# A graph-network kernel: more one-hot buffers, a shorter gather ring, and relation products spread over node groups

## The chip, the cores and the metric

The kernel runs on one core of a Trainium2 chip. The metric is the device time of one execution, in microseconds (us). Five engines work side by side, each with its own queue of instructions: PE multiplies matrices, DVE and ACT work on vectors, POOL here issues the indirect gathers, SP issues plain transfers. They meet only at semaphores. "Wait" below is a semaphore wait in an engine's queue.

## What is computed

The reference runs two graph layers and two feed-forward layers over 2500 nodes of 256 features and 80000 edges. The change touches the first graph layer and the counting of edges that the second one uses:

```python
W = jnp.einsum('rb,bio->rio', comp, basis)          # 8 relations, 4 bases
H = jnp.einsum('ni,rio->nro', x, W)
msg = H[src, etypes]                                # one row per edge
agg = jax.ops.segment_sum(msg, dst, num_segments=2500)
out = agg + x @ loop_weight + bias_param
# dst = sort(int(2500 * uniform ** 2)): low nodes have most edges
```

## The kernel before

**Edges.** The edges are sorted by target node and cut into 625 chunks of 128, one edge a partition. The nodes are cut into 100 groups of 25 (GP), five groups (JT) to a tile of 125 nodes, 20 tiles (NT). A group needs every chunk that holds one of its edges. One chunk used for one group is a *visit*; visits come in pairs (a group with an odd number gets one empty visit more, and none has under four). A chunk that the group before has used last is not gathered again.

**Gather stage (groups 3 to 99).** For each chunk POOL gathers 128 rows of `h_table` (the normalised node features and an identity row) into one slot of `ring` (`indirect_dma_start`, line 499); ACT writes the 128 row numbers into `slots` before it (`fill`, line 1183), and waits there on `used` until the slot's old chunk is done with. The ring has RING = 25 slots. SP passes on each landing as `landed_ok` (line 395). For each visit DVE makes two one-hot matrices (`hots`): `hot_key` (line 805, 128 x 500, bf16), which counts edges by source, and `hot_rel` (line 806, 128 x 100), weighted by the relation's bases. PE multiplies both with the slot (`two_visits`): the key matmul (line 1530) into a bank that counts, the relation matmul (line 1535, two passes) into one that sums. Both one-hot tiles have two buffers, and DVE waits for both on one semaphore, ahead of line 805:

```python
dve.wait_ge(used, n + (u + RING - 1))   # the visit before the last has gone through PE
```

**Per group.** At the start of a group DVE loads the group's limits from `visit` into a register (`value_load` in `hot_lane`), and only then makes the first one-hots; PE has its limits loaded a group ahead (`look_ahead`). After its visits PE turns the sums of the group before (`turn_sums`, line 1550), ACT evicts them into `sumT` (`evict_turned`) and evicts the counts (`evict`), then feeds POOL with the slots of the group three ahead (`feed_most`, AHEAD = 3; `feed_rest`).

**Per tile.** In the second group (lane % 5 == 1) of the next tile PE makes the whole tile's relation products at once (`relations`, 20 matmul instructions of line 1562 and the bias); DVE adds the result to X one group later (`add_sum`), and ACT may fill `sumT` anew only then.

**Loops.** Groups 3 to 9 are written out; the other 90 run in a hardware loop of 6 iterations of 15 written-out groups (BODY_TILES = 3). Within a group the pairs after the first are a small loop.

**Head (groups 0 to 2).** Their many chunks are handled without gathers, in 15 steps of 5 nodes: DVE makes one-hots for a pair of chunks (`head_hots`, lines 773 and 776, two buffer pairs), PE multiplies them (`head_visits`, line 1595), and after each three steps PE forms products of 40 matmul instructions (`head_products`, line 1607).

**Counts.** By the reference's edges (seed 0) the stage has:

| groups | pairs of visits | gathers needed |
|---|---|---|
| 3 to 32 | 149 | 252 |
| 33 to 99 | 182 | 264 |

That is 662 visits and 516 gathers; the head has 65 pairs, 15 of them in its first step. The ring goes round in whole laps, so 525 gathers are issued. Before the head ACT fills slots for the first group alone: all but its last, and at most RING - 1 of them (17 of 18 here).

Of the kernel before, what the change touches and what calls it, by code (L numbers as in the profile page):

```python
# [6 lines left out]
BF16 = mybir.dt.bfloat16  # L7
# [3 lines left out]
ALU = mybir.AluOpType  # L11
# [34 lines left out]
BODY_TILES = 3  # L46
# [4 lines left out]
RING = 25  # L51
# [46 lines left out]
def gnn_ffn_kernel(nc, a, out, h_table, x_table):  # L98

    with ExitStack() as ctx:
# [28 lines left out]
        mid = Area("mid", RING * ROW)  # L130
# [91 lines left out]
        head_hot = strips16[:, 0:4, 2 * STAGE:2 * STAGE + HKEYS]  # L222
        src_hot = strips16[:, 0:4, 2 * STAGE + HKEYS:2 * STAGE + HKEYS + TP]
# [3 lines left out]
        ring16 = mid.anew().take(RING * ROW, P, BF16).rearrange("p (u n) -> p u n", u=RING)  # L227
        rows.anew()
        basis = rows.take((NB + 1) * KD * D).rearrange("p (b k o) -> p b k o", b=NB + 1, k=KD)
        hot_key = rows.take(KEYS, P, BF16).rearrange("p (u n) -> p u n", u=2)  # L230
# [9 lines left out]
        sumT = low.take(KD * (NB + 1) * TP).rearrange("p (k b n) -> p k b n", k=KD, b=NB + 1)  # L240
# [81 lines left out]
        used, key_hot, rel_hot, slot_ok, landed_ok = (sem(n) for n in ("used", "key_hot", "rel_hot", "slot_ok", "landed_ok"))  # L322
# [244 lines left out]
        def _(dve):  # L567
# [200 lines left out]
            def head_hots(h, col):  # L768

                n = dve.snap(made, min_val=0, max_val=NGRP * PAD)  # L770
                at = dve.snap(n % 2 * 2, min_val=0, max_val=2)
# [27 lines left out]
            def hots(g, col, deep):  # L799

                n = dve.snap(made, min_val=0, max_val=NGRP * PAD)
                for u in range(2):
                    c = bass.ds(col + u, 1)
                    dve.wait_ge(used, n + (u + RING - 1))
                    nc.vector.tensor_scalar(hot_key[:, u, :], key_win[:, deep, :], key_of[:, c], None, ALU.is_equal).then_inc(key_hot, 1)  # L805
# [10 lines left out]

            def hot_lane(at, tile, lane, deep):
                g = at + lane
                v = dve.value_load(visit[0:1, bass.ds(g + VOFF, 1)], min_val=VISIT_MIN, max_val=VISIT_MAX)  # L819
# [1052 lines left out]
```

## Time and profile before

| | us |
|---|---|
| median of 3 runs | 1725.92 (1723.19 to 1726.74) |
| the profiled execution | 1727.71 |
| its span | 1726.0 |
| PE busy | 1413.8 (82%) |
| DVE busy | 851.1 (49%) |
| ACT busy | 422.0 (24%) |
| POOL busy | 555.1 (32%) |

Times in the rows below are microseconds from the start of the span. Each says where in the program (L1530 is line 1530), on which engine and on which tiles; a bracket holds how long the engine sat idle before and what ended it. An idle time ended by "issue" ended with nothing that the profile shows. The kernel spends its first 70 us on loads, layer norm and edge columns, is in the head until about 218 us, in the gather stage until about 1000 us, and in the feed-forward and second graph layers after that.

### The profile page before, as it was taken

The numbers are of one execution on the slowest core, as the hardware profiler recorded it, in microseconds if no ns is written. First come the engines' busy times: TensorE is split into PE (matmuls) and PEld (weight loads), VectorE is DVE, ScalarE is ACT, GpSimd is POOL, SyncE is SP. The second block draws the span as 40 slices with busy tenths as digits, with TensorE's granted clock in tenths as the row PEclk, the third lists the DMA queues.
The fourth block names the chain that finished last, engine by engine and source line by source line (L and its number), as shares of the span: only waits on it lengthen the run. The fifth ranks groups of instructions, "written<-read, shape, count | busy, mean of one in ns | idle before, by whom it ended". The sixth has DMA issues, their size and how long they took to land.

```text
span 1726.0 us, 33272 instructions
## 1 busy us (share of the span) xinstructions
PE 1413.8 (82%) x5839; PEld 810.3 (47%) x5840; DVE 851.1 (49%) x2539; ACT 422.0 (24%) x1298; POOL 555.1 (32%) x598
## 2 busy tenths in 40 slices
PE   2778888788788788777878737989599979997998
PEld 1545644444444454444545424657244444445455
DVE  8566466565555455454544447962630150004666
ACT  3311122232223223222333313221100150004433
POOL 3210067777766656455454541000000000000000
PEclk7699999999999999899999968999699999999999
DMA  4400044444444333333233330000000000001000
GB/s 100 123 29 1 0 115 131 130 130 131 131 113 112 101 100 101 87 98 92 80 99 87 85 75 1 0 1 0 29 0 0 0 1 1 0 0 48 12 24 24
DMA packets 41574, 103.25 MB, mean 60 GB/s; under 512 B 10722, under 2 KB 23913, under 8 KB 41469
## 3 DMA queue, kind: packets, MB, share of 16 engines
q0 software_dynamic: 25680, 86.07, 18.1%
q1 hardware_dynamic: 15789, 16.15, 3.3%
q14 instruction: 85, 0.70, 0.1%
q8 instruction: 20, 0.33, 0.1%
HBM read 96.42 MB, written 5.76 MB: 59 GB/s over the span
## 4 chain that ended last, share of the span: by engine, by line
PE 42%; issue 31%; DVE 13%; DVEq 5%; DMA 4%; POOL 2%; ACTq 2%; ACT 1%; POOLq 0%; SPq 0%
PE bank L1535 9%; PE bank L1530 6%; PE bank L1562 5%; DMA mid<-h_table,slots 3%; PE bank L1803 3%; DVE rows L805 3%; PE bank L1595 3%; PE bank L1607 3%; PE bank L1686 2%; DVE rows L806 2%; DVE low L885 2%; DVE low L882 2%; PE bank L1676 2%; DVEq L819 1%; POOL mid L499 1%
## 5 line engine op out<-in xcount | busy, mean ns | idle before, releaser
L499 POOL DMA_INDIRECT mid<-h_table,slots x525 | 505.0, 962 | 449.0 <-ACT slots L1183 347.4
L1535 PE MATMUL bank<-mid,rows 128*100 x1324 | 413.4, 395 | 0.0
L805 DVE TENSOR_SCALAR rows<-rows,low 128x500 bf16<-128x500 uint16 x662 | 240.8, 364 | 289.9 <-PE bank L1535 255.4
L1530 PE MATMUL bank<-rows,mid 128*128 128x500 bf16 x662 | 256.1, 387 | 145.0 <-DVE rows L805 111.8
L1757 PE MATMUL bank<-adj,mid 125*128 (+1 forms) x1200 | 257.4, 376 | 10.4 <-DVE mid L965 9.8
L1535 PEld LDWEIGHTS bank<-mid,rows 128*100 128x100 f32 x1324 | 192.2, 169 | 62.6 <-issue 13.9
L1530 PEld LDWEIGHTS bank<-rows,mid 128*128 x662 | 63.9, 96 | 312.3 <-issue 293.6
L806 DVE SCALAR_TENSOR_TENSOR rows<-node_no,dst_of,low 128x100 f32 (+1 forms) x662 | 209.1, 316 | 0.0
L1757 PEld LDWEIGHTS bank<-adj,mid 125*128 (+1 forms) x1200 | 116.8, 97 | 150.5 <-DVE mid L965 10.1
L1183 ACT ACTIVATE slots<-src_of (+1 forms) x525 | 107.5, 205 | 267.4 <-PE bank L1535 191.7
L482 POOL TENSOR_TENSOR rstd<-veps,half 125x4 f32 (+1 forms) x20 | 20.2, 1011 | 324.7 <-DVE veps L593 324.7
L544 POOL TENSOR_TENSOR bn_rs<-bn_ve,half 128x2 f32<-128x2 f32 x3 | 2.1, 697 | 352.3 <-DVE bn_ve L938 352.3
L1020 DVE COPY rows<-bank 128x500 f32<-128x500 f32 x8 | 5.1, 673 | 211.4 <-PE bank L1757 211.4
L1595 PE MATMUL bank<-adj 128*125 x260 | 71.2, 388 | 28.5 <-DVE adj L776 15.4
L1562 PE MATMUL bank<-rows,low 128*125 128x256 f32 x400 | 92.5, 387 | 2.5 <-ACT low L1224 2.5
L1562 PEld LDWEIGHTS bank<-rows,low 128*125 128x125 f32 x400 | 74.7, 190 | 18.1 <-issue 4.7
L1686 PE MATMUL bank<-mid,low 128*125 128x256 f32 x320 | 71.2, 384 | 2.5 <-ACT low L1304 2.5
L1224 ACT ACTIVATE low<-bank 128x200 f32<-128x200 f32 x97 | 33.1, 341 | 155.7 <-PE bank L1550 154.7
L1676 PE MATMUL bank<-rows,mid 128*128 (+1 forms) x160 | 68.3, 583 | 1.8 <-ACT low L1304 1.1
L1686 PEld LDWEIGHTS bank<-mid,low 128*125 128x125 f32 x320 | 60.5, 190 | 13.9 <-issue 3.3
L1595 PEld LDWEIGHTS bank<-adj 128*125 x260 | 36.2, 144 | 61.1 <-issue 59.0
L1343 ACT ACTIVATE rows<-bank 128x500 f32<-128x500 f32 x12 | 6.2, 588 | 217.2 <-PE bank L1757 217.2
(291 smaller groups left out, 1521.1 us busy)
## 6 DMA issues: line engine op xcount, KB each, us to landing
mid<-h_table,slots POOLq DMA_INDIRECT x525, 2.9
h_table<-adj SPq DMA_DIRECT2D x5, 560.0 KB
X<-in_x SPq DMA_DIRECT2D x5, 448.0 KB
out_dram<-X SPq DMA_DIRECT2D x5, 448.0 KB
mid<-in_L_ffn_w SPq DMA_DIRECT2D x2, 1024.0 KB
rows<-in_L_gnn_basis SPq DMA_DIRECT2D x1, 1024.0 KB
adj<-in_L_ffn_eW SPq DMA_DIRECT2D x1, 512.0 KB
adj<-in_L_ffn_eb SPq DMA_DIRECT2D x1, 500.0 KB
```

The lines of the kernel that those rows point to most:

```text
L499: pool.indirect_dma_start(ring[:, u, :], None, h_table, bass.IndirectOffsetOnAxis(slots[:, u:u + 1], 0)).then_inc(gathered[u], 16)
L805: nc.vector.tensor_scalar(hot_key[:, u, :], key_win[:, deep, :], key_of[:, c], None, ALU.is_equal).then_inc(key_hot, 1)
L806: nc.vector.scalar_tensor_tensor(out=hot_rel[:, u, :].rearrange("p (b n) -> p b n", b=NB), in0=node_no[:, bass.ds(g * GP, GP)].unsqueeze(1 ...
L1183: nc.scalar.activation(slots[:, bass.ds(v % RING, 1)], src_of[:, col], ACT.Copy).then_inc(slot_ok, 1)
L1530: mm(bank[deep][:, 0:KEYS], ring16[:, at, 2 * D:2 * ROW].rearrange("p a n -> p (a n)"), hot_key[:, u, :], start=new and u == 0, stop=True, ...
L1535: mm(bank[3 + deep][0:BW, 0:D], hot_rel[:, u, :], ring[:, at, 0:D].rearrange("p a n -> p (a n)"), start=new and u == 0, stop=True, skip_gr ...
L1562: mm(bank[7][0:TP, 0:D], sumT[:, k, b, :], basis[:, b, k, :], start=(b == 0 and k == 0), stop=False)
L1595: last = mm(bank[2 * (h % 2) + i][0:TP, 0:HK2], w, head_hot[:, bass.ds(at + u, 1), i * HK2:(i + 1) * HK2].rearrange("p a n -> p (a n)"), s ...
L1607: last = mm(bank[4][0:HBW * R, 0:D], count_of[b % 2][:, t, :], rows_out[:, t, 0:D], start=(t == 0), stop=(t == NT - 1))
L1676: last = mm(bank[(m + 2) % 4][:, 0:GN], w1[:, k, m * P:(m + 1) * P], XT[:, k, bass.ds(g * GN, GN)], start=(k == 0), stop=(k == KD - 1))
L1686: last = mm(o, hT[:, m, j * TP:(j + 1) * TP], w2[:, m, :], start=(m == 0), stop=(m == HM - 1))
L1757: last = mm(bank[(5 * f + i) % 8][:, 0:GN], w, v, start=start and part == 0, stop=True, skip_group_check=True)
```

## The change

The one-hot tiles of the keys get four buffers (KBUF) and a semaphore of their own, `key_used`, that PE raises after each key matmul; DVE makes a visit's keys after waiting on that, and waits on `used` only ahead of `hot_rel`, which keeps its two. DVE loads the limits of the next group ahead, as PE did. The head's one-hots get four pairs. The relation products of a tile are spread: one basis' four matmul instructions in each of the next five groups, from two sum buffers in turn, and `add_sum` moves behind a later group's visits. The loop body doubles to 30 groups, so that it runs 3 times. The room for the buffers comes from the ring, which falls from 25 slots to 17. Cut to its core:

```diff
-BODY_TILES = 3
+BODY_TILES = 6
...
-RING = 25
+RING = 17
+KBUF = 4
...
-        head_hot = strips16[:, 0:4, 2 * STAGE:2 * STAGE + HKEYS]
-        src_hot = strips16[:, 0:4, 2 * STAGE + HKEYS:2 * STAGE + HKEYS + TP]
+        head_hot = strips16[:, 0:8, 2 * STAGE:2 * STAGE + HKEYS]
+        src_hot = strips16[:, 0:8, 2 * STAGE + HKEYS:2 * STAGE + HKEYS + TP]
...
+        hot_key = mid.take(KBUF * KEYS // 2, P, BF16).rearrange("p (u n) -> p u n", u=KBUF)
+        sum_b = mid.take(KD * (NB + 1) * TP).rearrange("p (k b n) -> p k b n", k=KD, b=NB + 1)
...
-        sumT = low.take(KD * (NB + 1) * TP).rearrange("p (k b n) -> p k b n", k=KD, b=NB + 1)
+        sums = [low.take(KD * (NB + 1) * TP).rearrange("p (k b n) -> p k b n", k=KD, b=NB + 1), sum_b]
...
-                at = dve.snap(n % 2 * 2, min_val=0, max_val=2)
+                at = dve.snap(n % 4 * 2, min_val=0, max_val=6)
                 dve.wait_ge(head_used, n + 1)
...
+                at = dve.snap((n >> 1) % 2 * 2, min_val=0, max_val=KBUF - 2)
                 for u in range(2):
                     c = bass.ds(col + u, 1)
+                    dve.wait_ge(key_used, n + (u + 1))
+                    nc.vector.tensor_scalar(hot_key[:, bass.ds(at + u, 1), :].rearrange("p a n -> p (a n)"), key_win[:, deep, :],
+                                            key_of[:, c], None, ALU.is_equal).then_inc(key_hot, 1)
                     dve.wait_ge(used, n + (u + RING - 1))
-                    nc.vector.tensor_scalar(hot_key[:, u, :], key_win[:, deep, :], key_of[:, c], None, ALU.is_equal).then_inc(key_hot, 1)
                     nc.vector.scalar_tensor_tensor(
...
+            ahead = dve.alloc_register("ahead")
+
+            def look_ahead(g):
+                dve.reg_mov(ahead, dve.value_load(visit[0:1, bass.ds(g + VOFF, 1)], min_val=VISIT_MIN, max_val=VISIT_MAX))
+
             def hot_lane(at, tile, lane, deep):
                 g = at + lane
-                v = dve.value_load(visit[0:1, bass.ds(g + VOFF, 1)], min_val=VISIT_MIN, max_val=VISIT_MAX)
+                v = dve.snap(ahead, min_val=VISIT_MIN, max_val=VISIT_MAX)
                 first = known(dve, from_reg, v & (FIRSTS - 1), 1, PRE + CH - 4)
                 end = known(dve, to_reg, first + (v >> 13), 5, PRE + CH)
                 dve.wait_ge(win_ok, g + 1)
                 dve.sem_inc(dve_passed, 1)
                 hots(g, first, deep)
-                if lane % JT == 2 and not (isinstance(tile, int) and lane < JT):
-                    add_sum(tile + (lane // JT - 1))
+                look_ahead(g + 1)
                 with dve.Fori(first + 2, end, 2) as c:
                     hots(g, c, deep)
                 nc.vector.tensor_scalar(key_win[:, deep, :], key_win[:, deep, :], float(DEEP * KEYS), None, ALU.add).then_inc(win_ok, 1)
-
+                if lane % JT == 1 and not (isinstance(tile, int) and lane < 2 * JT):
+                    add_sum(tile + (lane // JT - 2))
+
+            look_ahead(FG)
             for lane in range(FG, HEAD):
                 hot_lane(0, 0, lane, lane % DEEP)
             with dve.Fori(0, BODIES) as i:
                 for lane in range(BODY):
                     hot_lane(i * BODY + HEAD, i * BODY_TILES + HEAD_TILES, lane, (HEAD + lane) % DEEP)
+            add_sum(NT - 2)
             add_sum(NT - 1)
...
-            def evict_turned(at, tile, lane):
+            def evict_turned(at, tile, lane, odd=0):
                 g, t, j = at + lane, tile + lane // JT, lane % JT
                 act.wait_ge(z_t, g + 2)
                 act.sem_inc(act_passed, 1)
+                sumT = sums[(lane // JT + odd) % 2]
                 if j == 0:
-                    act.wait_ge(agg_ok, t)
-                    act.sem_inc(act_passed, 1)
+                    if not (isinstance(t, int) and t < 2):
+                        act.wait_ge(agg_ok, t - 1)
+                        act.sem_inc(act_passed, 1)
...
+            pe.sem_inc(key_used, KBUF)
...
-            pe.sem_inc(head_used, 2)
+            pe.sem_inc(head_used, 4)
...
+                key_at = pe.snap((n >> 1) % 2 * 2, min_val=0, max_val=KBUF - 2)
...
-                    mm(bank[deep][:, 0:KEYS], ring16[:, at, 2 * D:2 * ROW].rearrange("p a n -> p (a n)"), hot_key[:, u, :],
-                       start=new and u == 0, stop=True, skip_group_check=True)
+                    mm(bank[deep][:, 0:KEYS], ring16[:, at, 2 * D:2 * ROW].rearrange("p a n -> p (a n)"), hot_key[:, bass.ds(key_at + u, 1), :].rearrange("p a n -> p (a n)"),
+                       start=new and u == 0, stop=True, skip_group_check=True).then_inc(key_used, 1)
...
-            def relations(t):
-
-                pe.wait_ge(zt_ev, t * JT + (JT + 1))
-                if isinstance(t, int) and t == 0:
-                    pe.wait_ge(hs_ev, KD * HBN)
-                pe.wait_ge(xn_ok, t + 2)
-                pe.wait_ge(agg_read, t + 1)
-                for b in range(NB + 1):
-                    for k in range(KD):
-                        mm(bank[7][0:TP, 0:D], sumT[:, k, b, :], basis[:, b, k, :], start=(b == 0 and k == 0), stop=False)
-                mm(bank[7][0:TP, 0:D], ones[0:1, 0:TP], bias_row, start=False, stop=True).then_inc(agg_ok, 1)
+            def relations(t, odd, b):
+
+                if b == 0:
+                    pe.wait_ge(zt_ev, t * JT + (JT + 1))
+                    if isinstance(t, int) and t == 0:
+                        pe.wait_ge(hs_ev, KD * HBN)
+                    pe.wait_ge(xn_ok, t + 2)
+                    pe.wait_ge(agg_read, t + 1)
+                for k in range(KD):
+                    mm(bank[7][0:TP, 0:D], sums[odd][:, k, b, :], basis[:, b, k, :], start=(b == 0 and k == 0), stop=False, skip_group_check=True)
+                if b == NB:
+                    mm(bank[7][0:TP, 0:D], ones[0:1, 0:TP], bias_row, start=False, stop=True, skip_group_check=True).then_inc(agg_ok, 1)
...
-                if lane % JT == 1 and not (head and lane < JT):
-                    relations(tile + (lane // JT - 1))
+                if lane % JT and not (head and lane < JT):
+                    relations(tile + (lane // JT - 1), (lane // JT + 1) % 2, lane % JT - 1)
+                elif lane % JT == 0 and not (head and lane < 2 * JT):
+                    relations(tile + (lane // JT - 2), lane // JT % 2, NB)
...
-            relations(NT - 1)
+            relations(NT - 2, 0, NB)
+            for b in range(NB + 1):
+                relations(NT - 1, 1, b)
```

## Rows read from the trace of the kernel before

**Rows 1.** Page, busy tenths in 40 slices, POOL.
```profile
POOL 3210067777766656455454541000000000000000
```

**Rows 2.** Page, costliest groups: busy us, mean ns, idle before.
```profile
L499 POOL DMA_INDIRECT mid<-h_table,slots x525 | 505.0, 962 | 449.0 <-ACT slots L1183 347.4
...
L805 DVE TENSOR_SCALAR rows<-rows,low 128x500 bf16<-128x500 uint16 x662 | 240.8, 364 | 289.9 <-PE bank L1535 255.4
L1530 PE MATMUL bank<-rows,mid 128*128 128x500 bf16 x662 | 256.1, 387 | 145.0 <-DVE rows L805 111.8
...
L806 DVE SCALAR_TENSOR_TENSOR rows<-node_no,dst_of,low 128x100 f32 (+1 forms) x662 | 209.1, 316 | 0.0
```

**Rows 3.** Timeline of group 57 and the start of 58.
```profile
720.94 0.38 PE L1530 MATMUL bank<-rows,mid 128*128 128x500 bf16 x1
...
721.90 0.35 DVE L805 TENSOR_SCALAR rows<-rows,low 128x500 bf16<-128x500 uint16 x1 [0.76 <-PE bank L1535]
...
722.45 0.38 PE L1530 MATMUL bank<-rows,mid 128*128 128x500 bf16 x1
...
724.04 0.38 PE L1530 MATMUL bank<-rows,mid 128*128 128x500 bf16 x1
...
724.69 0.37 PE L1530 MATMUL bank<-rows,mid 128*128 128x500 bf16 x1
...
725.92 0.35 DVE L805 TENSOR_SCALAR rows<-rows,low 128x500 bf16<-128x500 uint16 x1 [1.04 <-PE bank L1535]
...
726.49 0.38 PE L1530 MATMUL bank<-rows,mid 128*128 128x500 bf16 x1 [0.82 <-DVE rows L805]
...
728.63 0.38 PE L1530 MATMUL bank<-rows,mid 128*128 128x500 bf16 x1 [0.56 <-DVE rows L805]
```

**Rows 4.** Timeline, one tile's relation products and what follows them.
```profile
715.36 4.58 PE L1562 MATMUL bank<-rows,low 128*125 128x256 f32 x20
...
720.49 0.43 PE L1548 MATMUL bank<-ident,rows 125*128 125x125 f32 x2
```

**Rows 5.** Timeline, PE's first visit of a body iteration (group 55).
```profile
702.53 0.60 PE L1530 MATMUL bank<-rows,mid 128*128 128x500 bf16 x1 [4.13 <-DVE rows L805]
```

**Rows 6.** Waits of 215 to 1000 us: total, times, longest.
```profile
DVE rows L805 <- issue: 22.7, 6, 4.3
```

**Rows 7.** Windows of the whole core, the gather stage in two parts.
```profile
270.00:485.00 215.00, 175.92 (x730) 95.82 (x730) 121.52 (x417) 55.54 (x241) 163.23 (x170) 0.99 0.47 131
485.00:997.00 512.00, 411.12 (x1745) 242.00 (x1744) 259.08 (x905) 150.95 (x623) 284.25 (x296) 0.97 0.34 95
```

**Rows 8.** Chain that ended last, 285 to 345 us.
```profile
323.18 2.90 DMA mid<-h_table,slots
...
326.40 0.38 PE bank L1530
```

**Rows 9.** Timeline of POOL, first gather after the head.
```profile
219.15 0.94 POOL L499 DMA_INDIRECT mid<-h_table,slots  x1 [124.68 <-ACT slots L1183]
```

**Rows 10.** Timeline of DVE in the head.
```profile
79.16 0.42 DVE L773 TENSOR_TENSOR adj<-node_no,rows 128x250 uint16 x1
...
80.51 0.42 DVE L773 TENSOR_TENSOR adj<-node_no,rows 128x250 uint16 x1
...
85.01 0.42 DVE L773 TENSOR_TENSOR adj<-node_no,rows 128x250 uint16 x1 [0.37 <-PE bank L1595]
...
86.52 0.42 DVE L773 TENSOR_TENSOR adj<-node_no,rows 128x250 uint16 x1 [0.41 <-PE bank L1595]
```

**Rows 11.** Window of the head with gathers running.
```profile
80.00:90.00 10.00, 6.71 (x27) 3.38 (x26) 7.72 (x22) 0.27 (x2) 7.63 (x8) 1.00 0.43 118
```

**Rows 12.** Timeline of PE, the last turn and the last products.
```profile
990.42 0.39 PE L1550 MATMUL bank<-ident,low 100*128 100x100 f32 x2 [0.79 <-ACT low L1207]
993.31 6.27 PE L1562 MATMUL bank<-rows,low 128*125 128x256 f32 x20 [2.49 <-ACT low L1224]
```

**Rows 13.** Timeline of DVE after the gather stage.
```profile
1015.99 0.48 DVE L841 TENSOR_SCALAR mid<-ones,wr_col 128x128 f32<-128x128 f32 x2 [15.33 <-DMA br_col<-in_L_ffn_br]
```

More of the change, by code:

```diff
@@ L129, in gnn_ffn_kernel @@
         rows = Area("rows", NT * D)
-        mid = Area("mid", RING * ROW)
+        mid = Area("mid", 8000)
         low = Area("low", 5640)
@@ L227, in gnn_ffn_kernel @@
         ring16 = mid.anew().take(RING * ROW, P, BF16).rearrange("p (u n) -> p u n", u=RING)
+        hot_key = mid.take(KBUF * KEYS // 2, P, BF16).rearrange("p (u n) -> p u n", u=KBUF)
+        sum_b = mid.take(KD * (NB + 1) * TP).rearrange("p (k b n) -> p k b n", k=KD, b=NB + 1)
         rows.anew()
         basis = rows.take((NB + 1) * KD * D).rearrange("p (b k o) -> p b k o", b=NB + 1, k=KD)
-        hot_key = rows.take(KEYS, P, BF16).rearrange("p (u n) -> p u n", u=2)
         key_win = rows.take(DEEP * KEYS // 2, P, U16).rearrange("p (i n) -> p i n", i=DEEP)
@@ L320, in gnn_ffn_kernel @@
             "pick_ok", "rel_mm", "rel_ok", "weight_mm", "weight_ok", "diag_made", "ring_ok"))
-        used, key_hot, rel_hot, slot_ok, landed_ok = (sem(n) for n in ("used", "key_hot", "rel_hot", "slot_ok", "landed_ok"))
+        used, key_used, key_hot, rel_hot, slot_ok, landed_ok = (sem(n) for n in ("used", "key_used", "key_hot", "rel_hot", "slot_ok", "landed_ok"))
         gathered = [sem(f"gathered{u}") for u in range(RING)]
@@ L1231, in evictions @@
                 elif lane == 0:
-                    evict_turned(at - JT, tile - 1, JT - 1)
+                    evict_turned(at - JT, tile - 1, JT - 1, 1)
                 else:
@@ L1262, in head_bases @@
                 for k in range(KD):
-                    nc.scalar.activation(sumT[:, k, 0:NB, b * HBW:(b + 1) * HBW],
+                    nc.scalar.activation(sums[0][:, k, 0:NB, b * HBW:(b + 1) * HBW],
                                          bank[5][:, k * QS * NB:k * QS * NB + HBW * NB].rearrange("p (n b) -> p b n", b=NB), ACT.Copy).then_inc(hs_ev, 1)
@@ L1274, in _ @@
                     act.wait_ge(x0_t, 1)
-                    nc.scalar.activation(sumT[:, :, NB, :], bank[6][:, 2 * P:2 * P + KD * TP].rearrange("p (k n) -> p k n", k=KD),
+                    nc.scalar.activation(sums[0][:, :, NB, :], bank[6][:, 2 * P:2 * P + KD * TP].rearrange("p (k n) -> p k n", k=KD),
                                          ACT.Copy).then_inc(xn_ok, 1)
@@ L1288, in _ @@
                     evictions(i * BODY + HEAD, i * BODY_TILES + HEAD_TILES, lane, (HEAD + lane) % DEEP)
-            evict_turned(NGRP - JT, NT - 1, JT - 1)
+            evict_turned(NGRP - JT, NT - 1, JT - 1, 1)
             rest = act.value_load(rounds[0:1, 1:2], min_val=1, max_val=RING)
@@ L1588, in head_visits @@
                 n = pe.snap(summed, min_val=0, max_val=NGRP * PAD)
-                at = pe.snap(n % 2 * 2, min_val=0, max_val=2)
+                at = pe.snap(n % 4 * 2, min_val=0, max_val=6)
                 pe.wait_ge(head_src, n + 1)
```

## The prediction, made before the changed kernel was run

> **What bounds the kernel now.** I read the page's slices first, then its costliest groups, then the gather stage by windows, timeline and chain. The slices show POOL near its ceiling only from 220 to 480 us and lower after [rows 1]. The costliest groups show where PE stands idle: before the key matmul, 145.0 us, of which 111.8 us ended with DVE's keys; and DVE stood idle 289.9 us before those keys, 255.4 us of it for PE [rows 2]. Two engines that wait for each other with time to spare are short of buffers, not of speed.
>
> The stage has two parts with different bounds. In 270 to 485 us POOL makes 170 gathers, one each 1.265 us, though each is busy 0.96 us [rows 2, 7]; it never pauses longer than its own issue. A gather is used 3.2 us after it starts (323.18 to 326.40), 2.90 of it the transfer, and the chain runs through it to PE: the ring is empty [rows 8]. So the first part goes by gathers. In 485 to 997 us POOL makes 296 in 512 us, one each 1.73 us [rows 7]: it has slack, and the second part goes by the exchange between PE and DVE.
>
> That exchange is seen in group 57, the one behind a tile's products, where DVE had time to catch up. Its pairs start at 720.94, 722.45 and 724.04, 1.51 to 1.59 us apart, while within a pair a visit takes 0.65 us (724.04 to 724.69), so 1.30 us a pair if nothing waits [rows 3]. DVE starts the next keys 0.76 us after it fell idle, when PE frees the first visit's buffers, and the matmul follows the keys 0.55 us later (721.90 to 722.45) [rows 3]. At an ordinary group's start PE waits 0.82 us for DVE's first keys (they start 1.04 us late, with the limits' load before them) and 0.56 us for the second pair [rows 3].
>
> **The change, part by part.** *Before the head.* ACT now fills 16 slots for the first group, not 17, and the 18th gather, which started at 219.15 [rows 9], needs the first visit done. I read that as one gather and one visit's turn, 1.27 + 1.1, so +2.4 us on the gather series. After that the ring of 17 binds little: in the gather-bound part POOL is some 3 gathers ahead of PE (3.2 us at 1.265), in the rest at most three groups, 9 to 12 gathers. ACT, which fills earlier than POOL sends, will be held in groups of 12 to 16 visits up to six visits past its eviction, but PE asks for that eviction only at the next group's end, and POOL has filled slots in hand. I take 0 for it.
>
> *Groups 3 to 32.* They need 252 gathers. The 252nd starts at 219.15 + 234 x 1.265 + 2.4 = 517.6, is used 3.2 us later, and 0.65 for its visit, 0.98 for the turn (below) and 1.1 for a part of the products close the group: 523.5. PE could do them sooner: a group of 8 visits costs it 3 x 1.42 + 2.73 = 7.0 us against 6 or 7 gathers, 7.6 to 8.9.
>
> *Groups 33 to 99.* PE's time for a group of p pairs is (p - 1) x c plus the rest. The rest is 0.65, plus 0.98 from the last visit's start to the next group's first without its wait (724.69 to 726.49 less 0.82), plus a fifth of a tile's products, which took 715.36 to 720.49, 5.13 us [rows 3, 4], 1.03, and 0.07 for more entries: 2.73. The cadence c: four key buffers take the keys (0.364 us) out of the exchange, and what stays is `used`, `hot_rel` (0.316 us [rows 2]), PE. Its floor is 1.30 and its ceiling today's 1.55; the extra address registers on PE and DVE keep me from the floor. I take 1.42. With 182 pairs: 115 x 1.42 + 67 x 2.73 = 346.2 us. The gathers of these groups need 264 x 1.265 = 334 us, so PE leads by little and the gathers are a floor just below.
>
> *The limits ahead.* The 0.82 us at a group's start goes: while PE does its part of the products (1.03 us) and the turn, DVE makes the first pair. If that cover were gone, 0.82 us came back in each of 67 groups, 55 us. But the load now stands between first and second pair, about 1 us of DVE's queue; PE has 1.03 + 0.98 + 1.30 us of work meanwhile. It just fits; I allow 0 to 0.56 us a group (today's second wait) and take 5 us in all.
>
> *Spread products.* No matmul is added. `add_sum` waits for products finished a group earlier; queued behind it on DVE are the next group's keys, which have the turn and 1.03 us of products as cover. Nothing is charged.
>
> *Longer body.* DVE's keys were held six times by issue alone, 22.7 us, 3.8 each [rows 6], at the loop's heads; PE then ran its first matmuls at 0.60 us instead of 0.38 [rows 5], the lower of its two clock levels, 1.2 GHz, after an idle 4 us. Two backward jumps stay in groups 33 to 99 (at 40 and 70). I charge 5 us each, 10 us. The one at 25 falls away in the gather-bound part and gives nothing.
>
> So group 99 ends at 523.5 + 346.2 + 5 + 10 = 884.7, and the last turn starts 0.8 later, 885.5, against 990.42 [rows 12]: -104.9.
>
> *Head.* DVE not waiting makes a pair each 1.35 us (79.16 to 80.51); held by PE, each 1.51 (85.01 to 86.52) [rows 10]. The 50 pairs behind their step's first gain 0.16 each, 8 us. After the four products inside the head PE finds two more pairs ready, but its own limits load and DVE's reduction stand there; 1 us. I take -9. Bounds: -3 (a part of the first step alone) and -20 (PE fed at once after each product).
>
> *End.* The next stage starts with DVE's line 841, which waits 15.33 us for POOL's small loads [rows 13], and those queue behind the last gathers. 516 gathers in whole laps of 17 are 527, before 525: two more, +2.5 us. The rest products of tile 18 fall in the 2.49 us that PE waits for ACT there [rows 12].
>
> Sum: -104.9 - 9 + 2.5 = -111.4. The profiled execution took 1727.7 us, so 1616.3; it lies 1.8 above the median, so 1615.
>
> **Two rules of the Trainium skill.** With DVE busy 7.72 of 10 us, eight gathers took POOL 7.63 us, 0.95 each [rows 11], and the mean over all is 0.96 [rows 2]. The Trainium skill's "SBUF - State Buffer", section "Who interferes with whom", has DVE's two-port modes lock GpSimd out of their shared port for a whole instruction, descriptor writing included. By it a denser DVE would stretch the gathers, and the floor of the sum would rise; by the row it does not, and the sum goes by the row. The loop heads' six long waits [rows 6] are jumps of a whole body. "Runtime: NRT & Kernel Launch", section "Instruction fetch mechanics", says that a taken branch to a page no longer held stalls for a fetch; the trace agrees for the long jumps, and what it would make of a longer body is the slower rival below.
>
> **Rivals.** *Both floors* (8%): c = 1.30, no loss at the limits, the jumps half hidden. 115 x 1.30 + 182.9 + 5 = 337 against 334 of gathers: 23 us less, and up to 6 more in the head, 1586 to 1592. For it: PE's 0.65 a visit. *The cadence stays* (17%): PE's own issue, not the keys, makes the 1.55. Then 115 x 0.13 = +15: 1630. For it: the trace never shows PE fed early in a loop at full clock. *The load between the pairs* (14%): 0.5 us in 67 groups, less the 5 taken, +29: 1644. Against it: the 3.3 us of cover. *Gathers slowed by DVE* (6%): 499 gathers 0.07 us longer, from 0.95 to the 1.02 and more that single ones take, +35 on the floor, of which PE's 12 us lead absorbs some: 1640. *The buffers don't help* (4%): `hot_rel` keeps two, and DVE's queue is in order, so the exchange stays as tight. Left are the head, two jumps and 0.82 us in some of the groups: about 1690. *Slower* (3%): code is fetched anew at short jumps as well, or at a page's end in the written-out body of 30 groups. Each costs 3.8 us as at the heads; beyond 29 of them (111 / 3.8) the kernel is slower, and one in each of the 90 groups gives 1615 + 342 = 1957. Against it: 662 visits in loops have six such waits, and the small loops are as long as before. No measurable change: 1%. My own case, 1600 to 1625, has 47%.
>
> **The numbers.** Likeliest 1615. Below lies both floors with the larger head, 1577; above, the load between the pairs with a small head gain, 1650, which also holds the cadence and the gathers. The range 1577 to 1652 leaves out the failed buffers, the slower case, and the tails of the rest, some 15%. A measurement of this kernel tells 0.2%, 3.5 us, from no change; faster 0.94, same 0.02, slower 0.04.
>
> **What would show it.** Right: POOL with one gather each 1.26 us without pause from 221 us (less the head's gain) to about 520, and near it to the end; in groups with 6 visits pairs 1.3 to 1.5 us apart; no 0.82 us wait at group starts; two or three issue waits of 4 us; the idle before line 1530's matmul down from 145 us to under 60. Wrong: waits for keys in the second pair of most groups (the load), idle marked "issue" at each pair (PE's registers), gathers over 1.0 us, ACT's evictions late so that PE waits at line 1550 (the ring), or long issue waits within the body.

## The result

| | median us | range | ratio to before, 95% interval |
|---|---|---|---|
| before | 1726.3 | 1723.2 to 1733.2 | |
| changed | 1702.8 | 1698.9 to 1711.5 | 0.9865 (0.9817 to 0.9913) |

The change makes the kernel faster by 1.35%, 23 us. The prediction said 1615 us, 111 us faster, with a range from 1577 to 1652. The direction was right; the size was off by 88 us, and the result lies 51 us above the top of the range.

**The profile after.** First the page's costliest groups (busy us, mean ns, idle before), which answer to [rows 2]:

```profile
L501 POOL DMA_INDIRECT mid<-h_table,slots x527 | 505.1, 958 | 424.7 <-ACT slots L1196 316.5
L1552 PE MATMUL bank<-mid,rows 128*100 x1324 | 405.8, 388 | 0.0
L808 DVE TENSOR_SCALAR mid<-rows,low 128x500 uint16 x662 | 245.4, 371 | 239.3 <-PE bank L1547 180.6
L1547 PE MATMUL bank<-mid 128*128 x662 | 253.2, 382 | 138.5 <-DVE mid L808 80.9
...
L811 DVE SCALAR_TENSOR_TENSOR rows<-node_no,dst_of,low 128x100 f32 (+1 forms) x662 | 212.6, 321 | 65.1 <-PE bank L1552 58.7
L1547 PEld LDWEIGHTS bank<-mid 128*128 x662 | 63.7, 96 | 329.4 <-issue 322.7
```

PE still stands idle 138.5 us before its key matmul, hardly less than the 145.0 us of before; the prediction had asked for under 60. What ends less of it is DVE (80.9 us against 111.8). The gathers take 958 ns each, as before. Next the windows of the gather stage, which answer to [rows 7]:

```profile
270.00:485.00 215.00, 176.72 (x750) 96.04 (x750) 137.45 (x427) 59.26 (x257) 163.17 (x171) 1.00 0.47 131
485.00:970.00 485.00, 397.21 (x1719) 230.06 (x1718) 275.89 (x887) 148.63 (x614) 279.21 (x293) 0.99 0.36 100
```

In the first part POOL makes 171 gathers in 215 us, one more than before: it is bound by gathers as it was. In the second it makes 293 in 485 us, one each 1.66 us, where the prediction had them near 1.27: POOL has slack, PE does not reach it. The timeline of PE shows why (group 49, six visits, and the first visit of group 50):

```profile
643.18 0.38 PE L1547 MATMUL bank<-mid 128*128 x1
...
643.94 0.38 PE L1547 MATMUL bank<-mid 128*128 x1
...
645.68 0.38 PE L1547 MATMUL bank<-mid 128*128 x1 [0.93 <-SPq L397]
...
646.33 0.37 PE L1547 MATMUL bank<-mid 128*128 x1
...
647.48 0.38 PE L1547 MATMUL bank<-mid 128*128 x1 [0.34 <-DVE mid L808]
...
648.13 0.37 PE L1547 MATMUL bank<-mid 128*128 x1
...
648.77 1.03 PE L1579 MATMUL bank<-rows,low 128*125 128x256 f32 x4
...
649.89 0.38 PE L1547 MATMUL bank<-mid 128*128 x1
```

The wait at the group's start is gone: 648.13 to 649.89 is 1.76 us with 1.03 us of products in it, and no idle is marked. But from a pair's second visit to the next pair's first it takes 1.74 us (643.94 to 645.68) and 1.15 us (646.33 to 647.48). In the kernel before the medians over the groups 33 to 99 were 1.37 and 0.86 us; now they are 1.71 and 1.12. Both kinds of seam between pairs got about 0.3 us longer, where the prediction had made them shorter. The releasers named in these brackets mislead. The keys of the matmul at 647.48 are not those that DVE makes last but the ones before:

```profile
645.92 0.53 DVE L808 TENSOR_SCALAR mid<-rows,low 128x500 uint16 x1 [0.40 <-issue]
...
646.99 0.35 DVE L808 TENSOR_SCALAR mid<-rows,low 128x500 uint16 x1
```

They were finished at 646.45, 1.03 us before their matmul; the row at 646.99 holds the keys of the visit at 648.13. It is so everywhere: over the groups 33 to 99 of the changed kernel's trace the keys of a pair's first visit are done at least 0.25 us before their matmul in all 182 pairs (medians 1.23 us at a group's start, 1.30 in the second pair, 1.40 in the later ones). DVE is not what PE waits for. The end and the body's head, which answer to [rows 12] and [rows 5]:

```profile
964.16 0.39 PE L1567 MATMUL bank<-ident,low 100*128 100x100 f32 x2 [0.79 <-ACT low L1220]
```

```profile
581.20 0.59 PE L1547 MATMUL bank<-mid 128*128 x1 [5.26 <-DVE mid L808]
```

The last turn comes at 964.16 us, 26.3 us before that of [rows 12]; 2 us are lost behind it.

### The profile page after: what moved, and what is told of

Same layout as the page of the kernel before. It is cut to its first block, busy times and chain, and to the rows that moved or that the text cites. A ratio compares the mean times of both kernels' runs of the same rounds, so it can differ in the third digit from the quotient of the medians.

```text
span 1701.8 us, 35416 instructions
## 1 busy us (share of the span) xinstructions
PE 1400.2 (82%) x5839; PEld 799.0 (47%) x5840; DVE 889.0 (52%) x2539; ACT 422.5 (25%) x1300; POOL 555.4 (33%) x600
## 4 chain that ended last, share of the span: by engine, by line
PE 37%; issue 33%; DVE 11%; DMA 8%; POOL 3%; DVEq 3%; ACTq 2%; ACT 2%; POOLq 0%; SPq 0%
DMA mid<-h_table,slots 7%; PE bank L1552 7%; PE bank L1547 6%; PE bank L1825 3%; PE bank L1615 3%; PE bank L1627 3%; DVE mid L808 3%; POOL mid L501 3%; PE bank L1708 3%; PE bank L1579 2%; DVE low L898 2%; DVE low L895 2%; PE bank L1698 2%; DVEq L808 1%; PE bank L1806 1%
## 5 line engine op out<-in xcount | busy, mean ns | idle before, releaser
L1552 PE MATMUL bank<-mid,rows 128*100 x1324 | 405.8, 388 | 0.0
L808 DVE TENSOR_SCALAR mid<-rows,low 128x500 uint16 x662 | 245.4, 371 | 239.3 <-PE bank L1547 180.6
L1547 PE MATMUL bank<-mid 128*128 x662 | 253.2, 382 | 138.5 <-DVE mid L808 80.9
L811 DVE SCALAR_TENSOR_TENSOR rows<-node_no,dst_of,low 128x100 f32 (+1 forms) x662 | 212.6, 321 | 65.1 <-PE bank L1552 58.7
L1547 PEld LDWEIGHTS bank<-mid 128*128 x662 | 63.7, 96 | 329.4 <-issue 322.7
L1552 PEld LDWEIGHTS bank<-mid,rows 128*100 128x100 f32 x1324 | 178.8, 166 | 41.8 <-issue 5.5
L1221 ACT ACTIVATE adj<-bank 125x500 f32 (+1 forms) x97 | 59.0, 609 | 0.0
L1458 PE MATMUL bank<-ident,low 125*128 125x125 f32 x120 | 20.7, 330 | 45.8 <-DVE low L604 43.3
L1806 PE MATMUL bank<-low 128*125 128x256 f32 x160 | 43.5, 406 | 17.8 <-ACT low L1371 17.8
```

Of the source, the lines that this page charges most:

```text
L808: nc.vector.tensor_scalar(hot_key[:, bass.ds(at + u, 1), :].rearrange("p a n -> p (a n)"), key_win[:, deep, :], key_of[:, c], None, ALU.is ...
L811: nc.vector.scalar_tensor_tensor(out=hot_rel[:, u, :].rearrange("p (b n) -> p b n", b=NB), in0=node_no[:, bass.ds(g * GP, GP)].unsqueeze(1 ...
L1221: nc.scalar.activation(AT[:, :, bass.ds(g * GP, GP)], bank[deep][0:TP, 0:KEYS].rearrange("p (s n) -> p s n", n=GP), ACT.Copy, accum_out=ov ...
L1547: mm(bank[deep][:, 0:KEYS], ring16[:, at, 2 * D:2 * ROW].rearrange("p a n -> p (a n)"), hot_key[:, bass.ds(key_at + u, 1), :].rearrange("p ...
L1552: mm(bank[3 + deep][0:BW, 0:D], hot_rel[:, u, :], ring[:, at, 0:D].rearrange("p a n -> p (a n)"), start=new and u == 0, stop=True, skip_gr ...
L1806: mm(o, zs[:, j // 2, k, j % 2 * TP:(j % 2 + 1) * TP], gw[:, 2 * layer + 1, k, :], start=(k == 0), stop=False)
```

## What the queue rows show

A view that the prediction did not read shows what takes the time. It prices the work that an engine's queue does between matmuls: the page of one source line lists that too (PEldq; count: least, median, longest ns, first and last start). The key matmul's line before, PE's limits load before, and the key matmul's line after:

```profile
L1530 PEldq FUSED_REGOPS  x662: 97/102/128, 219.6 to 988.3; - x166
```

```profile
L1566 PEldq FUSED_REGOPS  x99: 167/173/192, 218.6 to 987.2; - x99
L1566 PEldq TENSOR_LOAD <-rows x98: 296/301/318, 218.2 to 986.8; - x98
```

```profile
L1547 PEldq FUSED_REGOPS  x1324: 60/112/166, 212.0 to 961.4; - x190
```

The durations of this line's address instructions sum to 69 us before and 141 us after, 72 us more in PE's queue. That is theory A: the queue's work stands in PE's series. Between the first and second pair PE's own limits load stands too, 0.30 + 0.17 us and two small instructions. The rivals: the exchange with DVE bounds (B), DVE's address work does (D), and DVE's moved load makes the second pair late (L).

## The experiments

Ratios are to the kernel before as it ran beside each (medians of 1725.0 to 1726.9 us), with 95% intervals. "Second pair" and "next pair" are the medians, over the groups 33 to 99, from the last visit of a pair to the first of the second and of a later pair; "start" is from the last visit of a group with lane % 5 of 2 to 4 to the next group's first (in the kernels with whole products none of these lie in it).

| kernel | us | ratio | second pair | next pair | start |
|---|---|---|---|---|---|
| before | 1726.3 | | 1.37 | 0.86 | 1.8 to 2.2 |
| changed | 1702.8 | 0.9865 | 1.71 | 1.12 | 1.8 |
| two_key_buffers | 1638.9 | 0.9485 (0.9467 to 0.9503) | 1.32 | 0.80 | 1.68 |
| load_behind_loop | 1725.5 | 0.9989 (0.9973 to 1.0005) | 1.71 | 1.12 | 2.04 |
| pe_registers_more | 1838.4 | 1.0656 (1.0632 to 1.0680) | 1.98 | 1.37 | 1.9 |
| toggled_key_address | 1747.1 | 1.0113 (1.0095 to 1.0131) | 1.90 | 1.27 | 1.9 |
| two_keys_pe_address | 1706.5 | 0.9876 (0.9845 to 0.9907) | 1.70 | 1.12 | 1.81 |
| two_keys_dve_address | 1651.1 | 0.9563 (0.9536 to 0.9590) | 1.37 | 0.89 | 1.68 |
| before_four_keys | 1793.8 | 1.0382 (1.0352 to 1.0412) | 1.70 | 1.13 | 1.9 to 2.1 |
| two_keys_pe_load_behind | 1647.4 | 0.9544 (0.9529 to 0.9559) | 0.64 | 0.92 | 2.2 |
| two_keys_load_at_start | 1649.7 | 0.9555 (0.9530 to 0.9579) | 1.38 | 0.78 | 1.8 |
| two_keys_one_semaphore | 1652.5 | 0.9566 (0.9549 to 0.9583) | 1.37 | 0.89 | 1.68 |
| two_keys_products_whole | 1684.9 | 0.9750 (0.9733 to 0.9766) | 1.37 | 0.79 | 1.5 |
| before_long_body | 1715.5 | 0.9941 (0.9925 to 0.9957) | 1.37 | 0.88 | 1.8 |
| before_head_four | 1718.3 | 0.9953 (0.9935 to 0.9971) | 1.37 | 0.87 | 1.8 to 2.2 |

**1. Two key buffers at fixed addresses.**

```diff
-KBUF = 4
+KBUF = 2
-                at = dve.snap((n >> 1) % 2 * 2, min_val=0, max_val=KBUF - 2)
-                key_at = pe.snap((n >> 1) % 2 * 2, min_val=0, max_val=KBUF - 2)
...
-                    mm(bank[deep][:, 0:KEYS], ..., hot_key[:, bass.ds(key_at + u, 1), :].rearrange("p a n -> p (a n)"),
+                    mm(bank[deep][:, 0:KEYS], ..., hot_key[:, u, :],
```

> The changed kernel, but with two key buffers at fixed addresses instead of four at an address that PE and DVE work out from a counter; the keys keep a semaphore of their own. Theory A (PE's address registers make the loop's pairs 1.77 us apart instead of 1.53): the pairs fall back to 1.5 us, 182 pairs of groups 33 to 99 by 0.25 are 45 us, so 1655 to 1670 us. Theory B (the exchange with DVE bounds, so fewer buffers cost time): the cadence stays at 1.77 or rises and the time is 1703 to 1730 us.

1638.9 us: half as many buffers, and 64 us less. Its line's page has the one address instruction of before again, and the timeline shows the groups 5.7 to 5.9 us long instead of 6.7:

```profile
L1545 PEldq FUSED_REGOPS  x662: 97/102/128, 211.2 to 893.0; - x166
```

```profile
623.96 0.37 PE L1545 MATMUL bank<-mid 128*128 128x500 bf16 x1
...
624.60 0.37 PE L1545 MATMUL bank<-mid 128*128 128x500 bf16 x1
...
625.86 0.38 PE L1545 MATMUL bank<-mid 128*128 128x500 bf16 x1 [0.45 <-DVE mid L807]
...
626.51 0.37 PE L1545 MATMUL bank<-mid 128*128 128x500 bf16 x1
...
627.29 0.38 PE L1545 MATMUL bank<-mid 128*128 128x500 bf16 x1
```

The next pair comes 0.78 us after the last visit (626.51 to 627.29), not 1.12. Theory B has fallen. The saving is above the 45 us expected, in part because the part bound by gathers gains too: group 33 starts at 514.9 us, against 526.6 in the changed kernel.

**2. More, or other, register work on PE.** The first of the two adds a division, a modulo and an addition ahead of each visit of the changed kernel; the second flips a register once a pair, on PE and DVE, in place of division and modulo.

```diff
+                    pe.reg_add(spare, spare, (n >> (2 + u)) % 2)
```
```diff
-                key_at = pe.snap((n >> 1) % 2 * 2, min_val=0, max_val=KBUF - 2)
+                at_key = pe.snap(key_at, min_val=0, max_val=KBUF - 2)
...
+                pe.reg_alu(key_at, key_at, 2, ALU.bitwise_xor)
```

> The changed kernel with a further division, modulo and addition of registers on PE ahead of each visit, a third of the work of the key address again or more (one or two more register instructions a visit). Theory A (PE's registers stand in the series): the pairs in loops come 0.1 to 0.3 us later, 182 pairs, so 18 to 55 us more, 1721 to 1758 us. Theory B (DVE bounds): PE has time over and the time stays within 5 us, 1698 to 1708 us.

> The changed kernel, four key buffers, but which pair of them is next is held in a register that is flipped by one exclusive-or a pair, on PE and on DVE, in place of a division and a modulo of the counter. If division and modulo are what PE's registers cost, most of the 45 us comes back: 1660 to 1675 us. If each register instruction costs alike, two of about ten register operations a visit go: 1690 to 1700 us. If DVE or the buffers bound, 1698 to 1708 us.

The addition cost 135 us, 0.41 us a pair (331 pairs), against at most 55 us expected; even the visits within a pair went from 0.65 to about 0.87 us apart. So theory A's place is right: PE's queue has little time over anywhere. In the trace PE's queue executes 566 instructions more, and the durations of all its instructions sum to 106 us more. The toggle was a miss. It took division and modulo off and still lost 44 us. The key matmul's line fell (a median of 85 instead of 112 ns), but the flip and the copy of its register stand at the seam of two pairs, and the next pair came at 1.27 instead of 1.12. So the number of instructions at the seam counts beside what they hold. What an instruction costs beside its own duration can be read from the traces: between the end of one and the start of the next in PE's queue lie at least 54 ns, and 60 ns in the median. With the toggle the queue has 656 instructions more and 5 us more of durations; 656 by 0.060 and 5 are 44 us, an estimate, where the loss is 44.3. For the addition the same estimate gives 566 by 0.060 and 106, 140 us, against 135.5.

**3. Which engine's address work.** Two buffers again, with the address through registers (always the same two buffers) on one engine alone.

```diff
+                key_at = pe.snap((n % 2 >> 1) * 2, min_val=0, max_val=KBUF - 2)
```

> The run with two key buffers (1639 us), but PE works out the key buffer's address again by the division, modulo and products of the change, from the counter (it always comes to the same two buffers); DVE's stays fixed. Theory A (the whole 64 us between 1703 and 1639 is PE's address work): 1690 to 1705 us, next pair in loops 1.1 us after the last visit instead of 0.78. Theory D (it is DVE's address work): 1639 to 1650 us. Both engines' work in one series: about half, 1660 to 1685 us.

> The same with the address worked out on DVE alone and fixed on PE. Theory A: 1639 to 1650 us. Theory D: 1690 to 1705 us. Both in one series: 1660 to 1685 us, and the two excesses over 1639 add up to 64 us or more.

On PE alone it costs 67.6 us (1706.5 against 1638.9), on DVE alone 12.2. The 662 instructions more would cost 118 us by an estimate as in part 2 (78 us of durations); some 50 of them stayed hidden, so the queue of the two-buffer kernel has some time over, and that of the changed kernel has none. The first has every interval of the changed kernel (1.70, 1.12). Theory A is shown; theory D's cost is about a sixth of it. Both together would make 1719; the changed kernel, with four real buffers, takes 1703. The 16 us between are the gain of two more buffers, or an overlap of the two costs; no run parts them.

**4. Four key buffers alone, on the kernel before** (ring of 17, semaphore and address as in the change).

> The kernel before with the key buffers of the change alone: four of them at a worked-out address, a semaphore of their own, ring of 17. If the address work outweighs the buffers (0.25 to 0.35 us a pair, 182 pairs, against a small gain of the buffers): 1750 to 1790 us, slower than before. If four buffers help by themselves: 1690 to 1720 us.

1793.8 us, 67 us slower than before, with the changed kernel's intervals (1.70 and 1.13). By itself this edit, with the shorter ring in it, is a loss; the others outweigh it. Its edit is the part of the diff on KBUF, RING, `key_used` and `key_at`.

**5. The load between the pairs.** First DVE's load, moved behind the loop in the changed kernel, and to the group's start in the one with two buffers; then PE's own, moved in `group` from between the pairs to behind the products. The first of the edits:

```diff
-                look_ahead(g + 1)
                 with dve.Fori(first + 2, end, 2) as c:
                     hots(g, c, deep)
+                look_ahead(g + 1)
```

> The changed kernel, but DVE loads the limits of the next group behind the group's last pair, not between its first and second. Theory L (the load delays the second pair's keys): the 1.71 us from the first pair's last visit to the second pair's first becomes 1.17 us as in groups with lane 1, in about 54 of the 67 groups, so 29 us less, 1672 to 1680 us. Rival (PE's own load and registers make the 1.71 us): no more than 5 us either way, 1698 to 1708 us. Second rival (the load moves to the group's start): 0.8 us come back there and the sum is 1703 to 1720 us.

> The run with two key buffers (1639 us), but DVE loads a group's limits at its start, as the kernel before does. If the load between the pairs costs what stands in front of the second pair (1.35 us against 0.64 us in groups with lane 1, 0.7 us in 4 of 5 groups) and the start has cover of products and turn: 1600 to 1615 us. If the start has no cover, 0.8 us come there and 0.7 go: 1635 to 1650 us.

> The run with two key buffers (1639 us), but PE loads the next group's limits behind the relation products, ahead of the turn, not between the first and second pair. Theory S (PE's own load and register work stand in its series, DVE's load does not): the second pair comes 0.8 us after the first instead of 1.35, the load hides under the 1.0 us of products, 54 groups by 0.55 are 30 us: 1605 to 1615 us. Theory L (the 1.35 us is DVE's load): unchanged, 1634 to 1644 us.

With DVE's load away from between the pairs the second pair stays at 1.71 us (changed kernel) and 1.38 (two buffers), and both runs lose, 22.7 and 10.8 us: theory L has fallen, and of the places tried the change's is the best for DVE's load. With PE's load moved the second pair comes after 0.64 us in all kinds of groups. So that gap, which [rows 3] mark as 0.56 us of waiting for DVE's keys, is PE's own limits load. The trace of the kernel before has it too, for the matmul at 728.63 (its keys, then PE's queue: the load and the address):

```profile
727.58 0.35 DVE L805 TENSOR_SCALAR rows<-rows,low 128x500 bf16<-128x500 uint16 x1 [0.58 <-PE bank L1535]
```

```profile
L1566 PEldq TENSOR_LOAD <-rows x1: 298/298/298, 727.4 to 727.4; - x1
```

```profile
L1530 PEldq FUSED_REGOPS  x1: 105/105/105, 728.5 to 728.5; - x1
```

The keys were finished at 727.93, 0.70 us before the matmul, which is also the median of the 67 second pairs; the address instruction came only at 728.5. The expected 30 us did not come either: the run takes 1647.4 us, 8.5 more than without the move. The time turned up elsewhere:

```profile
619.97 0.37 PE L1545 MATMUL bank<-mid 128*128 128x500 bf16 x1
...
622.18 0.38 PE L1545 MATMUL bank<-mid 128*128 128x500 bf16 x1 [0.37 <-SPq L397]
```

From the group's last visit to the next one's first it is 2.21 us now, not 1.68, and the next pairs within the loop come after 0.92, not 0.80. Moving work within a queue that has no slack moves the wait.

**6. The rest of the change, part by part.** The first two take a part out of the kernel with two buffers (`relations`, `evict_turned` and `add_sum` as before in the second), the other two put one alone into the kernel before.

```diff
-                    dve.wait_ge(key_used, n + (u + 1))
+                    dve.wait_ge(used, n + (u + RING - 1))
```
```diff
-BODY_TILES = 3
+BODY_TILES = 6
```
```diff
-        head_hot = strips16[:, 0:4, 2 * STAGE:2 * STAGE + HKEYS]
+        head_hot = strips16[:, 0:8, 2 * STAGE:2 * STAGE + HKEYS]
```

> The run with two key buffers (1639 us), but the keys wait for the visit's end (the semaphore used) as in the kernel before, not for a semaphore of the key matmul. If the separate semaphore is worth the 12 us that the other parts leave unexplained: 1647 to 1656 us, next pair in loops 0.86 us after the last visit instead of 0.78. If PE's registers alone set the pace: 1636 to 1642 us.

> The run with two key buffers (1639 us) with the relation products of a tile in one piece again, one sum buffer, add_sum in the group behind. If spreading them is what covers DVE's work at a group's start: four groups in five wait 0.5 to 0.8 us again, 54 groups, so 1666 to 1682 us. If the other parts had removed that wait anyway: 1634 to 1644 us.

> The kernel before with a body of 30 groups instead of 15, nothing else. If the heads of the body cost what the issue waits show: those at 55 and 85 go, about 4 us each, the one at 25 lies in the part bound by gathers, so 1715 to 1720 us. If the long body makes new waits within: 1726 us or more.

> The kernel before with four pairs of head buffers instead of two, nothing else. The first key matmul after the head came 7.4 us earlier in the changed kernel; if that is the head's buffers, it comes at 212.4 instead of 219.8 us here too. Behind it the gathers bind to group 32, so the time falls by 7 us only if the gathers start earlier as well: 1717 to 1720 us; if they don't, 1724 to 1728 us.

The keys' own semaphore is worth 13.6 us, the products' spreading 46.0, the long body 10.9 and the head's buffers 8.0 (from 1726.3); DVE's load ahead, from 5, 10.8. These five sum to 89.3 us, and the kernel with two buffers is 87.4 us faster than before. That is close, but in part luck: three are taken out of the faster kernel and two put into the slower one, and the sixth difference, the ring of 17 for 25, was not run alone. Spreading gains most because the PE array works on products while PE's queue goes ahead. It was expected to cover DVE's work at the starts, and the time came near the 1666 to 1682 us of that; but with whole products the keys at a group's start lie ready 0.68 us before their matmul too (median), and PE's queue waits for next to nothing there. A start without products takes 1.46 us, one with 1.03 us of products in it only 1.68: the products run while the queue does the start's work. Whole, they hide the load of the one group behind them (0.64 us to the second pair); spread, each group hides a part. By the medians, five groups of six visits, one of each lane, take 32.3 us with whole products and 29.4 us with spread ones.

**7. What would beat both.** A longer ring, which the two freed buffers leave room for; one wait for both rows of a pair; and PE's load behind the products.

```diff
-RING = 17
+RING = 21
...
-                    pe.wait_ge(landed_ok, i + (u + 1))
+                    if u == 0:
+                        pe.wait_ge(landed_ok, i + 2)
```

> The run with two key buffers (1639 us) with 21 ring slots, which the two freed buffers leave room for. If the ring of 17 holds back the gathers (17.7 us of PE's waits between 515 and 890 us end with a landing, and the first group waits for the 18th gather): 1622 to 1634 us. If it doesn't: 1636 to 1642 us.

> The run with two key buffers (1639 us), with one wait for the landing of both rows of a pair, so that one register addition and one wait a pair fall away on PE. If PE's sequencer bounds at about 0.1 us an instruction: 182 pairs by 0.05 to 0.1 us, 1620 to 1632 us. If the work within a pair is hidden by its own 0.65 us visit: 1636 to 1642 us. In the part bound by gathers it can cost a little.

> Two key buffers, 21 ring slots, PE's load behind the products and one landing wait a pair, all together, as a version that may beat both kernels. If the gains add to 1629 us: theory S 1595 to 1605 us; the gathers (264 by 1.265 us for groups 33 to 99, 334 us, against 376 us now) then come close to being the bound. Theory L: 1622 to 1632 us.

> Two key buffers, 21 ring slots and one landing wait a pair, with PE's load where the kernels before and after have it. If the ring's 10 us and the landing wait's 7 us add to 1639 us: 1620 to 1626 us. If both come out of the same waits for landings: 1627 to 1634 us.

They took 1629.4 (0.9447, 0.9425 to 0.9470), 1632.2 (0.9467, 0.9444 to 0.9490), 1638.9 (0.9498, 0.9472 to 0.9524) and 1630.7 us (0.9438, 0.9415 to 0.9460). Two buffers, 21 ring slots: 5.5% faster than before, 4.3% faster than the change. The two small gains are the same time, as the last run shows, and PE's load behind the products takes it away again. What the longer ring is worth is known only roughly: its executions took 1628.9 to 1629.5 us four times and 1637.2 and 1640.5, and the profiled one, one of the longer, has its last turn 3.4 us earlier than with 17 slots, where the medians differ by 9.5.

## Why the prediction was off

**The part bound by gathers** was to end, with the head's 9 us, at 514.5 us. The two-buffer kernel starts group 33 at 514.9, the changed one at 526.6. The step holds but for the cover it assumed: a group of eight visits was to cost PE 7.0 us against 7.6 to 8.9 of gathers, and group 33, of eight visits, now takes PE 8.5. 12 of the 88 us are here.

**The cadence c failed.** This is the wrong step: "its floor is 1.30 and its ceiling today's 1.55; the extra address registers on PE and DVE keep me from the floor. I take 1.42." The cadence was bounded on both sides by the old exchange, and the registers were allowed only to eat a gain. They have a price of their own, 0.34 us a pair (0.78 to 1.12), and no other bound above it: the pairs in the loops now come 1.12 + 0.65 = 1.77 us apart. The two-buffer kernel has 0.78 + 0.65 = 1.43. That this is the 1.42 predicted says nothing for the step: it was meant for four buffers, and to come from DVE's side. The price could be read before: an address instruction of 0.10 us stood in the queue rows ahead of each key matmul, and the diff adds a second.

**The second pair failed too**, in the same term. It was counted at c, 0.77 us behind the first pair's last visit, since the 0.56 us of [rows 3] were put down to DVE's keys; the mean over the groups 33 to 99 is 1.61 us. Of the excess, 0.40 us is the address work (mean 1.21 with two buffers) and 0.44 us PE's load. The sum: 67 second pairs by 0.84 are 56 us, 48 further pairs by 0.37 (mean 1.14) are 18, the first pairs, 0.75 instead of 0.65 us between their visits, 7, and the visits within the other pairs 3; that is 84. The starts, products, body heads and the limits' allowance took some 9 less than charged. 75 are left, and the 437.5 us from group 33 to the last turn (526.6 to 964.2) are 75.5 above the 362.0 predicted.

**Groups' starts, products and the limits' load: right.** No wait is left at the starts, and DVE's load does fit. But the reason given, cover for DVE, is not what the whole-product run shows (part 6): it is PE's queue that gains the cover.

**Body heads: right.** Two are left in these groups, and the one at 40 costs 5.26 us of idle, where 5 was charged. Alone the long body gave 10.9 us. The prediction had weighed the Trainium skill's "Runtime: NRT & Kernel Launch", section "Instruction fetch mechanics", by which a taken branch to a page no longer held stalls: the long jumps still do, and no new long issue waits appeared within the body of 30 groups.

**Head: right by luck.** The first key matmul comes at 212.4 us against 219.8, 7.4 us, where 9 was taken. But 8 of the 9 were to come from DVE making a pair each 1.35 us, and it still makes one each 1.50 us and is held by PE, as in [rows 10]:

```profile
84.86 0.42 DVE L775 TENSOR_TENSOR adj<-node_no,rows 128x250 uint16 x1 [0.27 <-PE bank L1615]
...
86.36 0.42 DVE L775 TENSOR_TENSOR adj<-node_no,rows 128x250 uint16 x1 [0.41 <-PE bank L1615]
```

The first product starts at 119.9 us in both kernels, so the 31 pairs ahead of it gained nothing. All of the gain lies behind the four products inside the head, to which the prediction gave 1 us: there PE finds one more pair ready and takes it 0.68 us behind the one before, not 1.57; with what follows it is nearly 2 us each time. The kernel before with the head's buffers alone shows the same.

**End: right.** It cost 2.0 us where 2.5 was taken.

**Gathers slowed by DVE: no.** DVE is busy 137 us of the first window, not 122, and a gather takes 958 ns, not 962. The lock-out of the Trainium skill's "SBUF — State Buffer", section "Who interferes with whom", would have stretched them had DVE's work here taken the shared port; no run here shows it.

**The rivals.** "The cadence stays: PE's own issue, not the keys, makes the 1.55" was the true mechanism, with a chance of 17%, but priced as if the change added nothing to that issue: a cadence of 1.55, not 1.77. Its sign, idle time marked "issue", does not stand on the matmul's row but on that of its weight loads, above (322.7 us of 329.4; before it was 293.6 of 312.3). "The load between the pairs" (14%) fell as a matter of DVE's load. "The buffers don't help" (4%) was close for the keys' buffers: four of them bring at most 16 us over two, less than their address costs. The range's lower end has a slip: both floors and the larger head give 1581, not 1577, which changes nothing here.

## What to carry to other kernels

Before a buffer is picked by a counter, count the queue instructions that its address adds per use, on both engines, and multiply: here 0.11 us each and 0.06 us between two of them, beside a matmul of 0.38 us. Where the trace marks short idle times before the same instruction in every turn of a loop, read what the engine's own queue does there before the other engine is blamed: the releaser named is the one that the profile saw last, not the one that takes the time. Ask when the work of the engine named was done: here the keys lay ready 1.2 to 1.4 us before their matmul. Here two buffers at fixed addresses beat four at computed ones.

## What the runs showed of the chip

A page of the profile for one source line lists the queue's own work: on PE a fused register instruction took from 46 ns (the relation matmul's address, median) to 207 ns (the address with the added division and modulo), a load of one number from a tile into a register 301 ns, with 173 ns of register work around it. In the kernel before, a compare-and-branch took PE's queue 213 ns in the median (67 to 237) and DVE's 56 (43 to 80). PE's are of two kinds: 137 that jump back to the loop's start took 207 to 237 ns, 97 that leave the loop 67 to 84. So 0.21 us of each seam between a loop's pairs is the jump. The Trainium skill's "Advanced Engine Details and Errata", section "Control Flow Timing", has about 108 ns for it; no kind of row here lies there, and the measured ones stand. PE's row is of the kernel before, DVE's of the changed one, where it is the same:

```profile
L1577 PEldq COMPARE_BRANCH  x234: 67/213/237, 223.7 to 988.8; - x117
```

```profile
L836 DVEq COMPARE_BRANCH  x234: 43/56/80, 215.4 to 960.1; - x117
```

PE's queue gets well ahead where long matmuls keep the array busy: behind 5 us of products the load and the register work of a pair's start vanish (0.64 us to the second pair), behind 1 us some of it does. Between visits of 0.65 us the two-buffer kernel still hid some 50 of the 118 us that a second address adds, by the estimate of part 3; the changed kernel, with that address in it, hid next to none of what was added (44.3 us of 44 and 135.5 of 140 came through).
